# SyncE's and GpSimd's loops over the batches written out, in a transformer block with attention and a mixture of experts

**Profiler page.** One profiled execution on the slowest core, in us unless ns is written; L12 is line 12 of the kernel. 1 busy time (PEld: TensorE's weight loads), 2 busy tenths in 40 slices (PEclk: granted clock), 3 DMA queues, 4 the chain that ended last, 5 costly groups with the idle time before them and its releaser, 6 DMA issues.

```text
span 1190.9 us, 20543 instructions
## 1 busy us (share of the span) xinstructions
PE 1108.2 (93%) x6444; PEld 862.2 (72%) x6444; DVE 780.3 (66%) x2404; ACT 628.1 (53%) x1840; POOL 477.9 (40%) x524
## 2 busy tenths in 40 slices
PE   6699999999999999999999999999999999998792
PEld 3488777877688767877687768887688768885471
DVE  3567658774787568775777568775777378764541
ACT  2367635765377535764377625763476626762120
POOL 1223114651455324650455234641555234532364
PEclk8899999999999999999999999999999999999896
DMA  9353404450345104540345114530354114530893
GB/s 303 119 123 77 85 1 121 128 125 1 89 107 142 37 18 124 131 100 1 88 116 133 36 34 109 146 85 1 89 139 115 33 40 107 133 78 19 252 227 37
DMA packets 87551, 114.62 MB, mean 96 GB/s; under 512 B 16346, under 2 KB 51096, under 8 KB 87456
## 3 DMA queue, kind: packets, MB, share of 16 engines
q1 hardware_dynamic: 68416, 98.56, 32.8%
q0 software_dynamic: 7168, 6.20, 2.7%
q10 hardware_dynamic: 11872, 8.65, 2.6%
HBM read 35.56 MB, written 15.11 MB: 43 GB/s over the span
## 4 chain that ended last, share of the span: by engine, by line
PE 62%; DVE 16%; ACT 5%; issue 5%; POOL 5%; DMA 3%; SPq 2%; ACTq 1%; POOLq 0%; DVEq 0%
PE PS L816 11%; PE PS L795 9%; PE PS L776 5%; PE PS L775 5%; PE PS L774 5%; PE PS L974 3%; DVE probs L1408 3%; PE PS L945 3%; PE PS L805 2%; PE PS L924 2%; PE PS L926 2%; PE PS L744 2%; PE PS L746 2%; PE PS L745 2%; PE PS L748 2%
## 5 line engine op out<-in xcount | busy, mean ns | idle before, releaser
L1153 ACT ACTIVATE probs<-probs,nmax 128x512 f32<-128x512 f32 (+3 forms) x512 | 283.3, 554 | 170.7 <-DVE nmax L1408 167.8
L1408 DVE CUSTOM_DVE_ANT_0 probs<-PS,cmask 128x512 f32<-128x512 f32 (+3 forms) x512 | 229.3, 487 | 90.8 <-PE PS L776 90.6
L774 PE MATMUL PS<-kTh,qT 128*128 128x512 f32 (+3 forms) x512 | 177.0, 346 | 5.2 <-DMA qT<-qstage 5.2
L1162 ACT ACTIVATE pT<-PS 128x384 f32<-128x384 f32 (+3 forms) x320 | 125.3, 454 | 80.6 <-PE PS L795 80.6
L776 PE MATMUL PS<-kTh,qT 128*128 128x512 f32 (+3 forms) x512 | 165.8, 324 | 0.0
L775 PE MATMUL PS<-kTl,qT 128*128 128x512 f32 (+3 forms) x512 | 165.3, 323 | 0.0
L569 POOL TENSOR_TENSOR qr<-qr 128x512 f32<-128x512 f32 x64 | 81.5, 1274 | 206.5 <-DVE qr L1394 206.3
L795 PE MATMUL PS<-ident,probs 128*128 128x128 f32 x1280 | 158.4, 275 | 5.7 <-DVE nmax L1408 3.3
L795 PEld LDWEIGHTS PS<-ident,probs 128*128 128x128 f32 x1280 | 139.6, 140 | 19.8 <-issue 14.4
L816 PE MATMUL PS<-pT,kmat 128*64 128x512 f32 (+3 forms) x1024 | 152.0, 439 | 0.3 <-issue 0.3
L631 POOL DMA_INDIRECT tab_dram<-entry,slot x112 | 111.6, 996 | 33.1 <-issue 27.3
(11 more groups left out here) (254 smaller groups left out, 1808.7 us busy)
## 6 DMA issues: line engine op xcount, KB each, us to landing
qT<-qstage SPq DMA_DIRECT2D x128, 256.0 KB
qT<-qstage SPq DMA_DIRECT2D x256, 128.0 KB
x_in<-in_x SPq DMA_DIRECT2D x8, 512.0 KB, 4.0
modb<-mod_dram SPq DMA_DIRECT2D x8, 512.0 KB, 4.6
h_dram<-mod_dram SPq DMA_DIRECT2D x8, 512.0 KB, 9.3
h_dram<-h SPq DMA_DIRECT2D x8, 512.0 KB, 3.3
out<-base SPq DMA_DIRECT2D x8, 512.0 KB, 3.5
pT<-in_wo SPq DMA_DIRECT2D x1, 2048.0 KB, 10.9
```

Source lines behind the costliest of these rows:

```text
L774: pe.matmul(PS[:, bank, 0:n], qh, kTh[:, 0:n], start=True, stop=False)
L1153: act.activation(probs[:, UO[u]:UO[u] + UW[u]], probs[:, UO[u]:UO[u] + UW[u]], ACT.Exp, scale=-1.0, bias=nmax[:, u:u + 1], accum_out=psums ...
L1162: cp = act.activation(pT[:, h, 0:i + 1, bass.ts(i, P)], PS[:, bank, col:col + UW[u]].rearrange("p (j q) -> p j q", q=P), ACT.Copy)
L1408: dve.tensor_tensor_reduce(out=probs[:, UO[u]:UO[u] + UW[u]], in0=PS[:, SBANK[u], 0:UW[u]], in1=cmask[:, S - UW[u]:S], scale=-1.0, scalar= ...
```

**Timings so far.**

| what | value |
|---|---|
| time, median of 3 runs | 1194.12 us (1193.44 to 1194.33) |
| the profiled execution | 1192.75 us, its span 1190.9 us, granted clock 0.981 |
| TensorE busy | 1108.2 us, 93% of the span |
| VectorE busy | 780.3 us, 66% |
| ScalarE busy | 628.1 us, 53% |
| GpSimd busy | 477.9 us, 40% |
| chain that ended last | TensorE 62%, VectorE 16%, ScalarE 5%, issue 5%, GpSimd 5%, DMA 3%, SyncE's queue 2% |
| SyncE's longest wait by total (line 97, for VectorE's `qstage`) | 519.2 us in 48 waits, the longest 45.6 us |
| TensorE busy, 380 to 510 us | 126.58 us of 130.00 |
| instruction fetches | queue q8: 53 packets, 0.87 MB; queue q14: 42 packets, 0.34 MB |

**Computes.**

```python
mod = (silu(c) @ wmod).reshape(8, 6, 1, 256)
sa, ca, ga, sb, cb, gb = (mod[:, i] for i in range(6))
ga, gb = (2 * (g >= 0) - 1) * maximum(abs(g), 0.25)      # for g = ga and g = gb
h = layernorm(x) * (1 + ca) + sa
x = x + ga * attention(h)      # latent attention: 16 heads, 128 + 64 rotary features, causal softmax
h = layernorm(x) * (1 + cb) + sb
x = x + gb * ffn(h)            # shared gated FFN (352) + 16 experts (176), the best 4 per token,
                               # at most 128 tokens for each expert over all 4096 tokens
```

**Change tried.** Both loops become Python loops, so the program holds six copies of the body, with the batch number a constant in each. The jumps go, and with them the registers for the waits' targets and for the DRAM addresses. `wait_alone` has nothing to do but the wait itself where its target is a constant. The work, its order on each engine, its buffers and its semaphores stay.

```diff
@@ block.sync @@
             gate_rows(0)
-            with sp.Fori(0, B - 2) as b:
+            for b in range(B - 2):
                 batch(b, b + 1, True)
             batch(B - 2, LAST, False)
@@ block.gpsimd @@
             widen(NPAIR - 1)
-            with pool.Fori(0, B - 2) as b:
+            for b in range(B - 2):
                 between(b, b + 1, True)
             between(B - 2, LAST, False)
```

**Predicted.** TensorE was taken as the bound, busy 126.58 of 130.00 us in looped batches. Quicker GpSimd waits, 0.2 to 0.4 us over six batches, make 1.2 to 2.5 us: 1192.6 us expected, 8 in 10 for 1190.4 to 1194.6 us.

**Outcome.** New time over old: 0.9985, so close to no change.

| | before | after |
|---|---|---|
| median | 1193.4 us | 1192.1 us |
| lowest to highest, 22 runs each | 1191.32 to 1198.65 us | 1187.68 to 1194.57 us |

The ratio is 0.9985, with a 95% interval of 0.9978 to 0.9992. Of 1193.4 us that is 1.8 us less, at least 1.0 and at most 2.6 us: a gain clear of noise, and a very small one. The two medians alone lie 1.3 us apart.

What follows compares the result with a forecast made beforehand.

Steps and rivals of the forecast that it cites:

- three terms of 0.07 us: GpSimd's two waits for the second norm's variances and its wait for the sums of squares, each 0.07 us quicker per batch.
- places that it put at nothing: SyncE's jumps, registers and addresses, GpSimd's jump, and the path through the scatters and the root behind them: no gain.
- SyncE gives nothing: SyncE runs far ahead, waiting up to 45.6 us for VectorE, so dropping its jumps, registers and addresses gains nothing.
- The jump is hidden: GpSimd's loop jump falls where it next waits about 9 us for ScalarE's sums of squares, so it costs nothing.
- 0.07 us, read as the price of the wait on a register: Second norm's variance waits: 10.06 and 2.72 us in the written-out seventh step, 10.13 and 2.79 us looped; register blamed.
- 0.2 us for each batch, three waits of 0.07 us in the middle section: Two variance waits plus the wait for sums of squares, expected to match, save 0.2 us per batch in the middle section.
- The scatters keep their spacing, so the path through them gains nothing: Idle of 0.97 and 0.30 us in looped and written-out step alike, so scatters and the root behind gain nothing.
- The period checks this: 0.41 us less: Period between last scatters: 132.33 us over looped steps, 131.92 us from sixth to seventh, as check on the per-batch gain.
- The lighter work of the last step: Last batch lacks work such as the load of x; may explain part of the 0.41 us period difference.
- Fetching six copies could cost 1 us in each batch: Strongest opposite case: GpSimd stalls on instruction fetches where a root is awaited, about 1197 us; slower by over 0.2%: 0.11.

**Why the prediction was right in size, and where its steps missed.**

**Forecast: no change beyond 0.2% as the likeliest, a gain of 1.2 to 2.5 us.** Measured were 1.8 us less, 0.9985 (0.9978 to 0.9992), from 1193.4 to 1192.1 us in the medians. The size and direction held. That the sum came so near is in part luck: of its three terms of 0.07 us in each batch only two were handed on, and places that it put at nothing gave the rest.

**Main cause.** In the loop, GpSimd's helper puts a wait on a constant that has long been met ahead of the awaited wait, and with that each of GpSimd's answers comes 0.07 us later. Written out, the helper leaves the first wait away. The batch period fell from between 132.14 and 132.26 us to between 131.92 and 131.94 us (but for one of 132.74 us before, with a stalled scatter, and the last after, 132.06 us). With both loops written out and only that met wait put back ahead of GpSimd's waits, all targets constant, the period was 132.17 us: the whole gain gone. With the met wait put behind the awaited one it was 131.93 us, though both programs hold the same 246 further instructions. Of two waits ahead of one operation the one that the program writes last gets an instruction of its own, which the sequencer takes first. Where that is the awaited one, the trace has this instruction at the release (423.5 us) and the root behind it at 423.67 us, 0.17 us after ScalarE's end; where it is the met one, it is done 9.6 us before the root starts, and the root follows ScalarE's end by 0.10 us.

**"SyncE gives nothing": held.** SyncE's loop alone written out left the period at 132.17 us and the time at 0.9997 (0.9987 to 1.0006) of the kernel before; GpSimd's alone brought the period to 131.92 us, and the time to 0.9991 (0.9979 to 1.0003), whose interval reaches 1: the trace separates the two, the times do not.

**"The jump is hidden": held.** With GpSimd's loop written out but the loop's form of wait kept, the period was 132.19 us, as in the loop (132.14 to 132.26 us). Jump and target arithmetic together cost nothing that shows.

**"0.07 us, read as the price of the wait on a register": size right, reading wrong.** The comparison of a looped with a written-out step in the old trace gave the amount, but two things differ between them, the register and the met wait ahead. With registers and the met wait ahead the period was 132.19 us, with constants and the met wait ahead 132.17 us: the register costs nothing.

**"0.2 us for each batch, three waits of 0.07 us in the middle section": sum near, terms wrong.** The measured difference is 0.24 us between the periods with the met wait ahead and behind (132.17 - 131.93). The wait for the sums of squares gives its 0.07 us (GpSimd starts 0.17 us after ScalarE's end before, 0.10 us after). The two variance waits give 0.06 us together and not 0.14: with the slow form in those two alone the period was 131.99 us, as VectorE's next wait, for ScalarE, took up the rest (1.18 us with them slow, 1.25 us with them quick). The remaining 0.11 us comes from outside the middle section. One part is the widening of the softmax sums in the first head pair, for which TensorE's weight load (line 805) was idle 0.36 us before and 0.29 us after. The other 0.04 to 0.05 us comes in around the scatters and the root behind them. The prediction did not name the widening and put the path through the scatters at nothing.

**"The scatters keep their spacing, so the path through them gains nothing": wrong.** The spacing did stay, 0.97 us and 0.30 us of idle. But the scatters start behind a rotary operation that waits for ScalarE, and that answer is quicker too. So the row of scatters moves as a whole, and the root behind it: VectorE's operation that waits for this root starts 0.20 us later in the batch with the met wait ahead than behind, where its operations just before are 0.14 us later.

**"The period checks this: 0.41 us less": a mixture.** Of the 0.41 us between looped and written-out step, about 0.24 us is the wait's form. 0.11 us comes from one batch with a stalled scatter (132.74 us against 132.2 us, spread over five periods). Some 0.02 us comes from the sixth step, whose period is about 0.1 us longer than the one before it in every kernel profiled, and what is left, 0.04 us, is less than the looped periods of that run differ among themselves. The lighter work of the last step, to which the prediction gave a part, shows nothing: in the kernel after its period is 131.93 us, and the first four are 131.91 to 131.95 us. The upper end of the forecast, 2.5 us, counted these as gain. Six steps at 0.24 us are 1.4 us, inside the measured 1.0 to 2.6 us.

**"Fetching six copies could cost 1 us in each batch": did not come.** The fetch queue moved 47 packets instead of 42, and all periods of written-out steps are 131.92 to 132.06 us. The price named for it, about 1197 us, does not follow from its own terms either: six batches at 1 us on top of the forecast 1192.6 us would be 1198.6 us.

**What to carry to other kernels.**

Where an engine idles for a release that others hang on, look at how its wait is built: let the awaited semaphore be the first that the program waits for, put waits that are surely met behind it, and look in the trace for which wait the inserted instruction holds. On GpSimd here the order was worth 0.07 us per release and 0.24 us per batch, measured with both loops written out and all targets constant. Whether it can be had inside a loop was not run: there the target is in a register, and the met wait ahead is what puts the register's wait into an instruction of its own. Multiply by what is handed on, not by the number of waits, since 43 waits in a batch go through the helper and the period lost only what three or four of them cost. And when one trace holds a changed and an unchanged copy of a stretch, it gives the size of an effect for nothing, but only as many causes as differ between the two: separate them before naming one.

**What the runs showed that was not expected.**

The order of two waits before one operation matters, and whether the target is a register or a constant does not; both are shown above.

One scatter stalls in every run, always the 57th of 112, the ninth in its batch. Timeline of GpSimd before:

```profile
635.21 0.98 POOL L631 DMA_INDIRECT tab_dram<-entry,slot  x1 [0.30 <-issue]
640.67 0.99 POOL L631 DMA_INDIRECT tab_dram<-entry,slot  x1 [4.48 <-DVE qr L1394]
```

And after:

```profile
635.94 0.98 POOL L631 DMA_INDIRECT tab_dram<-entry,slot  x1 [0.30 <-issue]
640.86 0.99 POOL L631 DMA_INDIRECT tab_dram<-entry,slot  x1 [3.93 <-issue]
```

Its start lies 4.88 to 5.54 us after the one before it, in all eight kernels profiled, where 1.28 us is the rule. At 4.9 us the batch keeps its period; at 5.46 us (before) the period is 132.74 us, and with GpSimd's loop alone written out, at 5.54 us, 132.52 us. So the same stall costs a run between nothing and 0.6 us, which is a third of the gain studied here. It comes at the same count whatever the code, so the change has no part in it. It also comes at nearly the same time, 634.7 to 636.9 us after the start, so these runs do not tell a cause that goes by the count from one that goes by the time; why it comes was not tried.
